# A three-hop graph attention kernel: the output stage begun within hop 2, and steps of all stages moved by a tick

### What does this kernel compute?

```python
h = relu(layernorm(x)); x = x + gnn1(h, edge_index, W1, b1, W2, b2)
h = relu(layernorm(x))
norm = deg_inv[row] * deg_inv[col] * edge_weight
Q = relu(h @ Wq + bq); K = h @ Wk + bk; V = h @ Wv + bv      # (n, 8, 8)
hidden = V * hopwise[0]
for hop in range(3):
    if hop == 0:
        Kj = relu(K[row] + ef)
        M = segment_sum(norm * einsum('ehi,ehj->ehij', Kj, V[row]), col)
    else:
        M = segment_sum(norm * M[row], col)
    H = einsum('nhi,nhij->nhj', Q, M)
    nrm = sqrt(sum((H / sqrt(8)) ** 2, -1))
    hidden = hidden + hopwise[hop + 1] * H / maximum(1, nrm)
out = x + hidden
```

### What was edited?

- The output stage's steps get a table of their own, `F_STEP`: one at each third tick from E0 + 10 on, and one at each tick from E0 + CU + 2 on. The ring of finished rows has 12 buffers instead of 3.
- In the hops, a group's sums are copied to SBUF one tick later (`COPY_AT`), and the masked copy has two buffers.
- The state carried over the partitions' border after hop 1 is made in hop 1's last ticks.
- In the first hop, TensorE and ScalarE do the key, value and query part of a unit one tick after its transposes, and the transposes come last in a tick; the ring of gathered rows has 5 buffers instead of 4.
- In the node pass, the second layer norm's rows are put ahead of the edges' on ScalarE, and its transposes, product and residual come two ticks sooner. Its second copy is a Relu on values that are not negative.
- ScalarE does, within an output step, the root and the copy of finished rows ahead of the copy of turned rows.

```diff
-RT = 4
+RT = 5
+NR = 12
-F0 = E0 + CU - 4
-END = F0 + CU + 3
+F_STEP = {}
+for g in range(E0 + 10, E0 + 3 * CU):
+    if (g >= E0 + CU + 2 or (g - E0) % 3 == 1) and len(F_STEP) < CU + 7:
+        F_STEP[g] = len(F_STEP) - 3
+END = max(F_STEP)
+COPY_AT = {min(2 * m + 5, CU + 2 + m - GROUPS): m for m in range(GROUPS)}
...
-        gh, gm = ring("g", [P, 2 * EH, D], 2, s_hops), sb("g_first", [P, 2 * EH, D], F32, s_hops)
+        gh, gm = ring("g", [P, 2 * EH, D], 2, s_hops), ring("g_first", [P, 2 * EH, D], 2, s_hops)
+        rowf = ring("rows", [P, EH, D], NR, s_hops)
...
 # SyncE
-                if g == F0 - 3:
+                f = F_STEP.get(g)
+                if f == -3:
...
-                u = g - F0 + 3
-                if 0 <= u < CU:
-                    load_back(u)
+                if f is not None and 0 <= f + 2 < CU:
+                    load_back(f + 2)
...
 # GpSimd
                 pool.wait_ge(rows_set, u + 1)
+                if u >= 3:
+                    pool.wait_ge(row_put[u % 3], landed(u - 3, u % 3, 3, 16 * EH))
...
-                        in_=rowf[u % 3][:, k, :], in_offset=None,
+                        in_=rowf[u % NR][:, k, :], in_offset=None,
...
 # ScalarE, node pass: ahead of the edges' rows, instead of behind them
+                m = DENSE_AT.get(g - 6)
+                if m is not None:
+                    wait(act, turned2_d, m - 1)
+                    normalise(qp, 0, HT, lambda k: h1d[m % 2][:, k, :],
+                              lambda k: x1d[m % RX][:, 0, k, :]).then_inc(h1_d, 1)
-                m = DENSE_AT.get(g - 9)
+                m = DENSE_AT.get(g - 7)
                 if m is not None:
                     act.wait_ge(turned2_d, m + 1)
                     wait(act, mm3_d, m)
-                    act.activation(hT2d[:, :], ptd[:, :], ACT.Copy).then_inc(copied2_d, 1)
+                    act.activation(hT2d[:, :], ptd[:, :], ACT.Relu).then_inc(copied2_d, 1)
...
 # ScalarE, first hop
-                u = g - C0
+                u = g - C0 - 1
                 if 0 <= u < CU:
                     p = pkz[u % 2]
-                    act.wait_ge(turned_z, u + 1)
-                    wait(act, q_mm, u - 1)
-                    act.activation(hTz[u % 2][:, :], pTz[:, :], ACT.Copy).then_inc(copied_z, 1)
                     act.wait_ge(kv_z, u + 1)
...
+                u = g - C0
+                if 0 <= u < CU:
+                    act.wait_ge(turned_z, u + 1)
+                    wait(act, q_mm, u - 1)
+                    act.activation(hTz[u % 2][:, :], pTz[:, :], ACT.Copy).then_inc(copied_z, 1)
...
 # ScalarE, hops
-                    m = group_ready(u - 3) if 0 <= u - 3 < CU else None
+                    if hop == 1 and u == CU:
+                        act.wait_ge(carried, 2)
+                        act.activation(crow[:, :], bank[7][:, :], ACT.Copy).then_inc(crow_set, 1)
+                    m = COPY_AT.get(u)
...
-                if g == E0 - 1:
-                    act.wait_ge(carried, 2)
-                    act.activation(crow[:, :], bank[7][:, :], ACT.Copy).then_inc(crow_set, 1)
-
-                u = g - F0
+                f = F_STEP.get(g)
+                if f is None:
+                    continue
+                u = f - 1
+                if 0 <= u < CU:
+                    act.wait_ge(clamped, u + 1)
+                    act.activation(qf[u % 3][:, 1, :], qf[u % 3][:, 0, :], ACT.Sqrt).then_inc(rooted_f, 1)
+                u = f - 3
+                if 0 <= u < CU:
+                    act.wait_ge(added, u + 1)
+                    wait(act, row_put[u % 3], landed(u - NR, u % 3, 3, 16 * EH))
+                    act.activation(flat(rowf[u % NR][:, :, :]), pso[u % 2][:, 0:W], ACT.Copy).then_inc(rows_set, 1)
+                u = f
                 if 0 <= u < CU:
                     act.wait_ge(turned_f, u + 1)
                     wait(act, added, u - 2)
                     act.activation(hTf[u % 3][:, :], pTo[:, 0:W], ACT.Copy).then_inc(copied_f, 1)
...
 # TensorE (the output step follows the hop's part in the tick, as before)
+                    if hop == 1 and u == CU - 1:
+                        ten.wait_ge(acc_h, T)
+                        ten.matmul(bank[7][:, :], carry[:, :], acch[(CU - 1) % 3][:, EH - 1, :], start=True,
+                                   stop=True).then_inc(carried, 1)
...
-                m = DENSE_AT.get(g - 8)
+                m = DENSE_AT.get(g - 6)
                 if m is not None:
                     ten.wait_ge(h1_d, m + 1)
                     turn_dense(2, h1d[m % 2], turned2_d)
...
-                u = g - F0 - 2
+                u = f - 2
                 if 0 <= u < CU:
                     p = pso[u % 2]
                     ten.wait_ge(back_in[u % RB], back_rows(u))
...
 # VectorE, hop 2
-                    m = group_ready(u - 4) if hop == 2 and 0 <= u - 4 < CU else None
+                    m = COPY_AT.get(u - 1) if hop == 2 else None
                     if m is not None:
                         i, k = GROUPS + m, group_of(m)
                         vec.wait_ge(g_done, i + 1)
-                        wait(vec, summed_x, m)
-                        vec.tensor_tensor(gm[:, 0:k, :], gh[m % 2][:, 0:k, :],
+                        wait(vec, summed_x, m - 1)
+                        vec.tensor_tensor(gm[m % 2][:, 0:k, :], gh[m % 2][:, 0:k, :],
```

More of the change, by code:

```diff
@@ L56 @@
 E0 = D0 + CU + 2
-F0 = E0 + CU - 4
-END = F0 + CU + 3
-DENSE_E = DU
+F_STEP = {}
[3 more added lines that the diff above has]
+END = max(F_STEP)
 DENSE_TICKS = [2 * k for k in range(1, DU + 1)]
@@ L141, in group_ready @@
     return u // 2 if u % 2 == 1 else (GROUPS - 1 if u == CU - 1 else None)
+COPY_AT = {min(2 * m + 5, CU + 2 + m - GROUPS): m for m in range(GROUPS)}
+assert len(COPY_AT) == GROUPS
 def gnn(nc, x, edge_w, edge_attr, src_tm, dst_tm, dst_tmf, dst_row, ends, ends_col, masks, dst_pm, src_pm, src_row,
@@ L196, in gnn @@
         hT1d, a1d, hT2d = (sb(n, [P, DW], F32, s_dense) for n in ("h0_turned", "mlp1", "h1_turned"))
-        sb("spare", [P, 1792], F32, s_dense)
+        sb("spare", [P, 1536], F32, s_dense)
         s_a = ExitStack()
@@ L249, in gnn @@
         gg, sqf = ring("gg", [P, HOPS, EH, D], RB, s_out), ring("gg_squares", [P, NH, HD], 3, s_out)
-        qf, rowf = ring("norms", [P, 4, NH], 3, s_out), ring("rows", [P, EH, D], 3, s_out)
+        qf = ring("norms", [P, 4, NH], 3, s_out)
         kvf, thf, xf, hTf = (ring("kv_back", [P, EH, 2 * D], RB, s_out), ring("row_back", [P, EH, D], RB, s_out),
@@ L320, in flat @@
             return ap.rearrange("p j f -> p (j f)")
-        def value_bank(m):
-            return pvd if m < DENSE_E else pbd
         def state_no(hop, u):
@@ L334, in load_x @@
                 wait(sync, x1_d, m - RX + 1)
-                if m == DENSE_E:
-                    for b in range(3):
-                        sync.wait_ge(m1_kept[b], landed(CU - 1, b, 3))
                 sync.dma_start(xn[m % RX][:, 0, :, :], dense_rows(x, m)).then_inc(x_in[m % RX], 16)
@@ L415, in _ @@
                                            fixs[:, 2 * c + k, :]).then_inc(fixed, 16)
-                m = DENSE_AT.get(g - 11)
+                m = DENSE_AT.get(g - 9)
                 if m is not None:
@@ L454, in _ @@
                 for hop, start in ((1, D0), (2, E0)):
-                    m = group_ready(g - start - 4) if 0 <= g - start - 4 < CU else None
+                    m = COPY_AT.get(g - start - 1)
                     if m is not None:
@@ L460, in _ @@
                                        gh[m % 2][:, 0:k, :]).then_inc(g_kept[m % 2], 16)
-                if g == F0 - 3:
+                f = F_STEP.get(g)
+                if f == -3:
                     for b in range(2):
                         sync.wait_ge(out_kept[b], landed(DU - 1, b, 2))
-                u = g - F0 + 3
-                if 0 <= u < CU:
-                    load_back(u)
+                    for b in range(3):
+                        sync.wait_ge(m1_kept[b], landed(CU - 1, b, 3))
+                if f is not None and 0 <= f + 2 < CU:
+                    load_back(f + 2)
         @block.gpsimd
@@ L565, in _ @@
             act.activation(warm[:, :], st[0][:, 0, 0:1], ACT.Sqrt)
-            for g in range(END + 4):
+            for g in range(END + 1):
                 qp, q = st[(g - 1) % RS], st[g % RS]
@@ L622, in _ @@
                     act.activation(a1e[:, :], pae[:, 0:W], ACT.Relu, bias=colc[:, 0:1]).then_inc(relued_e, 1)
[L623 to L627, removed]
                 m = DENSE_AT.get(g - 4)
@@ L722, in _ @@
                         act.activation(hTx[:, :], pTo[:, 0:P], ACT.Copy).then_inc(hTx_set, 1)
-                if u == 11:
+                if u == 41:
                     act.wait_ge(base_mm, 1)
                     act.activation(xbase[:, :], pxo[:, 0:D], ACT.Copy).then_inc(base_set, 1)
[L726 to L735, removed]
                 if 0 <= u < CU:
@@ L844, in _ @@
                     wait(ten, res_d, m)
```

(40 more changed lines are left out.)

### What does the profiler show before the change?

How to read it: one execution, slowest core, us unless ns; L and a number is a source line. 1 busy time by engine, 2 the same in 40 slices (tenths; PEclk the granted TensorE clock), 3 DMA queues, 4 the chain that set the end, 5 groups by cost and what they waited for, 6 DMA issues and landing times. The chain is left out here.

```text
span 1899.5 us, 22490 instructions
## 1 busy us (share of the span) xinstructions
PE 1378.5 (73%) x5821; PEld 856.7 (45%) x5821; DVE 1428.8 (75%) x3136; ACT 1152.2 (61%) x3227; POOL 1221.5 (64%) x1191
## 2 busy tenths in 40 slices
PE   3657878777778886678777277787488876877774
PEld 3545656655555654455544133333233332555552
DVE  6735666568787875699999799999355556799994
ACT  4758898969999998354555255554355554233331
POOL 7775665616666640777773577775677775477776
PEclk9777888879998888697898689889799998888887
DMA  4294333324545454699998588887333344466661
GB/s 125 74 44 124 87 108 87 89 73 110 146 124 145 126 136 99 177 313 293 320 320 294 181 292 304 307 311 293 89 100 105 102 121 141 118 176 174 179 173 34
DMA packets 280722, 314.12 MB, mean 165 GB/s; under 512 B 169080, under 2 KB 198640, under 8 KB 268051
## 3 DMA queue, kind: packets, MB, share of 16 engines
q1 hardware_dynamic: 223474, 246.63, 43.4%
q0 software_dynamic: 57120, 66.06, 14.0%
HBM read 214.82 MB, written 161.38 MB: 198 GB/s over the span
## 5 line engine op out<-in xcount | busy, mean ns | idle before, releaser
L919 PE MATMUL bank<-product,ident 128*128 128x512 f32 (+1 forms) x800 | 398.5, 658 | 158.4 <-DVE product L1263 158.4
L526 POOL DMA_INDIRECT state<-state_hop,slot_of_src x392 | 394.2, 1006 | 126.2 <-issue 109.8
L701 ACT ACTIVATE bank<-state,norm 128x512 f32<-128x512 f32 x392 | 251.6, 679 | 259.0 <-DMA state<-state_hop,slot_of_src 234.5
L1263 DVE TENSOR_TENSOR product<-bank,queries 128x512 f32<-128x512 f32 x392 | 260.5, 685 | 142.9 <-ACT bank L701 140.1
L919 PEld LDWEIGHTS bank<-product,ident 128*128 128x128 f32 x800 | 166.6, 213 | 390.6 <-DVE product L1263 197.2
L488 POOL DMA_INDIRECT x_edges<-in_x,dst_tiles x199 | 214.0, 1076 | 163.8 <-DVE x_edges L1178 95.7
L488 POOL DMA_INDIRECT x_edges<-in_x,src_tiles x199 | 218.1, 1096 | 101.1 <-issue 52.4
L502 POOL DMA_INDIRECT row_of_src<-node_rows,pos_int x196 | 195.3, 996 | 129.9 <-DMA node_rows<-row_new 63.7
L540 POOL DMA_INDIRECT out<-rows,dst_out x196 | 193.5, 987 | 96.3 <-issue 58.8
L828 PE MATMUL bank<-dst_steps,from_here 128*128 128x197 f32 x392 | 99.7, 410 | 111.7 <-ACT row_no L645 84.7
L1118 DVE RECIPROCAL stats<-stats 128x12 f32<-128x12 f32 (+2 forms) x108 | 24.9, 230 | 191.1 <-ACT stats L650 190.8
(11 more groups left out here) (220 smaller groups left out, 3078.6 us busy)
## 6 DMA issues: line engine op xcount, KB each, us to landing
state_hop<-acc SPq DMA_DIRECT2D x98, 1024.0 KB, 4.7
dst_row<-in_dst_row SPq DMA_DIRECT2D x50, 256.0 KB, 4.4
x_nodes<-in_x SPq DMA_DIRECT2D x49, 256.0 KB, 3.6
src_row<-in_src_row SPq DMA_DIRECT2D x49, 256.0 KB
out<-out_rows SPq DMA_DIRECT2D x49, 256.0 KB, 4.3
kv_rows<-kv SPq DMA_DIRECT2D x49, 256.0 KB, 3.0
gg<-head_sums SPq DMA_DIRECT2D x98, 128.0 KB
kv_back<-kv_rows SPq DMA_DIRECT2D x49, 256.0 KB
```

What stands on the lines that cost most here:

```text
L526: pool.indirect_dma_start(out=mg[u % 4][:, k, :], out_offset=None, in_=d_m[hop - 1], in_offset=bass.IndirectOffsetOnAxis(ap=sidx[:, t:t + ...
L701: act.activation(pw[t % len(pw)][:, :], mg[u % 4][:, k, :], ACT.Copy, scale=wn12[:, t:t + 1]).then_inc(weighted, 1)
L919: ins = ten.matmul(ph[:, 0:k * D].rearrange("p (c j) -> p c j", j=HD), ident[:, :], part, start=(r == 0), stop=(r == HD - 1))
L1263: vec.tensor_tensor(ihj(pr[m % 2][:, u % 2 * EH + k, :]), ihj(pw[t % len(pw)][:, :]), over_j(Q[:, t, :]), ALU.mult).then_inc(multiplied, 1)
```

### How long did it take before?

| | us |
|---|---|
| median of 3 runs | 1901.52 (1895.99 to 1910.92) |
| the profiled execution | 1901.34 |
| its span | 1899.5 |
| TensorE busy | 1378.5 (73%) |
| VectorE busy | 1428.8 (75%) |
| ScalarE busy | 1152.2 (61%) |
| GpSimd busy | 1221.5 (64%) |
| mean granted clock of TensorE | 0.849 of full speed |

### What was expected?

Bounds: VectorE in first hop and hop 1, GpSimd in hop 2, both at one pace in the output stage. 1901.5 - 35 - 5 - 3 + 20 to 24 gives 1882, put at 1880 us for the clock; range 1853 to 1908.

### What happened to the run time?

The edit cost 2.5% of the run time.

The changed kernel takes 1949.9 us (median of 10 runs), the kernel before 1902.5 us on the same chips: ratio 1.0246, 95% interval 1.0222 to 1.027. It is slower by 47 us, outside the range and on the other side. The profiled execution's span is 1950.1 us, with a mean granted clock of 0.825 instead of 0.849.

The account below looks back on a forecast made before the run.

Parts of the forecast that it names:

- the other side: The forecast's sign: faster by over 1% had chance 0.52, within 1% 0.31, slower 0.17.
- The front is touched only in the node pass: Front, to 760 us: only the node pass changes, ending two ticks sooner while edge work goes on; no term in the sum.
- The gap between the last gather and the first scatter: Between hop 2 and output stage, 1600 to 1650 us: GpSimd has 12 transfers where 39 would fit; closing it gains about 35 us.
- Output steps within hop 2: Hop 2: output steps load TensorE and make ScalarE wait; 39 us of lag, four state buffers hide about 15, 24 us back.
- The 3 us a step: Hop 2: estimated loss for each of 13 output steps moved there, 39 us of lag in all.
- the forecast's own sum for three ticks: Hop 2: three GpSimd ticks take 15.7 us; TensorE's one and a half groups plus an output step take 17.2 us.
- The joints of the first hop and hop 1: First hop and hop 1, both VectorE's: splitting and postponing steps returns only the joints, 5 us together.
- The carry a tick sooner: At the hops' border: the carry made one tick sooner gains 3 us.
- The clock helps a busier TensorE: Whole kernel: the clock may rise with a busier TensorE, so the forecast went from 1882 to 1880 us.
- The strongest way to slower: Hop 2: each output step stalls ScalarE a whole 7.85 us group, nothing hidden; 78 us against 43 gained, about 1925 us.
- the failed step: The front's step: only the node pass is touched, ending two ticks sooner while edge work goes on; no term for it.

### Why was the prediction wrong?

**The main cause.** The change makes the kernel 47 us slower because the front's second half turned from a pace set by ScalarE's own work into a loop between ScalarE and TensorE. Before, a block of 1024 nodes took 13.63 us, and ScalarE never waited. After, it takes 17.05 us: ScalarE waits 3.3 us in each block for TensorE's transposes, and TensorE 2.5 us for ScalarE's `e_mlp`. Nineteen such blocks (458.2 to 782.2 us) give 65 us of the 67.6 us by which the first hop began later (828.1 us instead of 760.5). By the profiles the other parts of the change gained 17 us, so that the spans differ by 50.6 us, and the medians by 47. With the node pass alone put back, the changed kernel took 1886.0 us against 1902.4. With the new node pass alone, the kernel before took 1963.4 us. And with ScalarE's copy `e_turned` and `e_mlp` moved directly behind the node rows and nothing else altered, the changed kernel took 1875.9 us against 1890.1, at 13.63 us a block.

**How the loop closes.** ScalarE runs its instructions in program order, and the 2.75 us of node rows were put between its copy of turned rows and `e_mlp`, which TensorE's next tick needs first. That the order binds is seen in ScalarE's 3.3 us of idleness ahead of the copy, while the normalising of rows stood behind it in the program: in the block shown it idled from 608.2 to 611.5 us, although VectorE had finished the statistics for those rows at 607.6 us. (The Trainium skill, TensorE: Matmul & The Clock Gate, Part 1 under "Architectural detail", calls ScalarE's queue strictly first in, first out. The trace agrees.) The node pass has two moves, its new order on ScalarE and its steps two ticks sooner. The order alone, in the kernel before, gave 1968.0 us and the two ticks alone 1951.9 us, both against 1902.4: in the latter, TensorE waits for the node rows themselves.

**What the clock did.** By the sum of its parts at the full level, the longer path fits. In the changed kernel, with the clock still at its full level (2.4 GHz), TensorE's part of the loop took 6.0 us (437.0 to 443.0 us), and ScalarE's takes 6.5: 12.5 us, below the 13.63 us of ScalarE's own work. Copies of turned rows, changed kernel, timeline of ScalarE:

```profile
431.79 0.57 ACT L583 ACTIVATE h_turned<-bank 128x512 f32<-128x512 f32 x1
444.08 0.57 ACT L583 ACTIVATE h_turned<-bank 128x512 f32<-128x512 f32 x1
458.17 0.60 ACT L583 ACTIVATE h_turned<-bank 128x512 f32<-128x512 f32 x1 [0.36 <-PE bank L768]
475.12 0.60 ACT L583 ACTIVATE h_turned<-bank 128x512 f32<-128x512 f32 x1 [3.21 <-PE bank L768]
492.13 0.60 ACT L583 ACTIVATE h_turned<-bank 128x512 f32<-128x512 f32 x1 [3.27 <-PE bank L768]
```

12.3 us for the first block (in which ScalarE had fewer edge rows to make, 10.9 us busy), 14.1 for the next, then 17.0 for good. In the second TensorE stood still for 2.6 us, and its next matmuls ran at the lower level (1.2 GHz). Timeline of TensorE, the same tick's first matmul before and behind that wait:

```profile
443.36 0.26 PE L774 MATMUL bank<-bias_three,ones_three 3*128 3x256 bf16 x1 [0.37 <-DVE x_edges L1187]
450.64 0.39 PE L774 MATMUL bank<-bias_three,ones_three 3*128 3x256 bf16 x1 [2.62 <-ACT e_mlp L632]
```

From then on the granted clock was 0.70 over 300 us, and in each block the tick behind the wait ran at the low level: 10.5 us instead of 6.0, which is what brings the loop to 17 us and keeps the wait in it. The Trainium skill, TensorE: Matmul & The Clock Gate, Part 1 under "What's actually happening", says that the default state is throttled and activity releases it; the trace agrees in that the level fell behind a pause and rose while TensorE worked. How much of the 3.4 us a block goes with the clock is seen in the kernel before with the new order on ScalarE alone. There TensorE waited 2.46 us for `e_mlp` in a block that took 14.13 us (460.93 to 475.06 us, clock 0.88: behind the wait the level fell and rose again within the tick, which took 7.5 us), and the next block, with the same instructions, took 17.04 us at 0.70. So some 0.5 us of the loss a block is there at 0.88, and 2.9 us come when the whole tick behind the wait runs at the low level. The low level without the long path is harmless: with `e_turned` and `e_mlp` moved ahead, a block took 13.64 us at a clock of 0.87. Shown is that the path through `e_mlp` or the node rows is needed for the loss, and that most of the loss goes with the clock; why the level came back within the tick in some blocks and not in the others is open, and no run held the clock up along the long path.

**The steps of the prediction, one by one.**

- *The front is touched only in the node pass, which ends two ticks sooner while edge work goes on: no cost.* This is the step that failed. It went by what the node pass's end was worth, and left out what its new place delays: priced at 0, it measured +67.6 us. The forecast gave no reason for the 0.
- *The gap between the last gather and the first scatter, about 35 us, closes.* Right: last gather at 1598.2 us and first scatter at 1634.5 us before, 1685.6 and 1686.9 us after, 36.3 us against 1.3. The 196 scatters took 253.5 us before and 252.0 us after.
- *Output steps within hop 2 cost 20 to 24 us through TensorE (13 steps at 3 us each, of which four state buffers hide 15).* The total came out as forecast. From the carry's write to the last gather it was 263.6 us before and 285.2 us after, 21.6 us more. The mechanism shows in hop 2's waits of the changed kernel, which before had 9.9 us in one wait for the turned rows:

```profile
ACT back_turned L739 <- PE bank L951: 41.6, 9, 8.2
POOL state L529 <- ACT bank L708: 23.1, 10, 4.0
```

  ScalarE stood 41.6 us behind TensorE's groups, at most 8.2 us at a time (a group takes 7.85 us), and GpSimd's gathers were held up by 23.1 us for state buffers (2.1 us before). The 3 us a step was a guess, as the forecast's own sum for three ticks (17.2 us for TensorE against 15.7 for GpSimd) is short by 1.5 us only. Measured were nine waits of 4.6 us on average, 41.6 us in place of 13 times 3 = 39, so that the total agrees in part by luck.
- *The joints of the first hop and hop 1 give 5 us.* They gave nothing: 298.9 us and 298.4 us from the first hop's memset to hop 1's, and 265.9 and 266.6 us from hop 1's first gather to its last store. Both stages are VectorE's, as was said, and kept its pace.
- *The carry a tick sooner gives 3 us.* 1.9 us: from the last store of hop 1's state to the carry's write 8.5 us before, 6.6 us after.
- *The clock helps a busier TensorE, 2 us.* No run shows this term by itself. The mean clock of the changed kernel fell, from 0.849 to 0.825.
- *The strongest way to slower: every output step stalls ScalarE for a whole group in hop 2, about 1925 us.* It was the wrong place: hop 2 kept to the estimate, and the loss lay in the front, before 830 us. Its sum is wrong too: 78 us against 43 gained is 35 us more than 1901.5, 1936.5 us and not 1925. That the kernel measured 1949.9 us says nothing for it.

Without the failed step, the total is near: 1880 us was forecast, and the changed kernel with the node pass as before took 1886.0 us, as the gap and the output steps came out as priced and the joints gave nothing. The profile had the warning. In the front before, ScalarE was 98% busy, and between 500 and 700 us TensorE's matmuls waited 15 times, 17.8 us in all, for rows that ScalarE had just copied, and its weight loads 20 times, 22.7 us, for `e_mlp`. (20 more waits, 18.5 us, were for VectorE.) So what ScalarE makes later also comes later to TensorE, and TensorE's transposes come back to ScalarE in the same block.

### What carries over to other kernels?

Where an engine is busy all the time, moving its work costs nothing in its own sum, but ask which instruction of another engine each moved piece now stands ahead of, and follow it round until it returns: here, from the copy of turned rows to the end of `e_mlp`, 3.85 us became 6.5 us, and the loop had to fit into 13.6. Count such a loop with TensorE at its low level too, since here the longer wait and that level came together: the loop was 12.5 us at the full level (the sum of its two parts) and 17 at the low one. Put first, in a tick, what the other engine waits for; here that one move was worth the whole loss.

### What did the runs show of the hardware that was not expected?

A pause of TensorE of 2.5 us in each block of 17 us went with a granted clock of 0.70 over hundreds of microseconds, although TensorE was busy 86% of the time. But the same pause of 2.46 us also stood in a block at 0.88 (the kernel before with the new order on ScalarE, 460.93 to 475.06 us). Three pauses in each 13.6 us, of at most 1.3 us, went with 1.00 for over 100 us (420 to 550 us in the kernel before), and two of at most 1.2 us with 0.87 to 0.89 (the changed kernel with the old node pass, 450 to 550 us). So the pauses alone do not tell the level; what else does was left open. At 0.87 the front with the old order lost nothing; in these kernels the clock cost time in the front only where TensorE stood in the loop.
